# Attention: probabilities of two head groups kept, four key tiles weighed in one go

## What was changed

`probs` gets 22 slots, two groups' worth, and unit j writes slot j mod 22. A group is weighed in one go, all four tiles one after the other, 32 instructions, after units 13, 24 and 35 and at the sequence's end. `pv_done` counts groups instead of tiles, so ACT waits for it only at the first unit of a group. The counts in the other waits follow.

```diff
+    slot_of = lambda j: j % (2 * RING)
-        probs = sb("probs", [P, RING, N])
+        probs = sb("probs", [P, 2 * RING, N])
             def end_of(s):
-                act.wait_ge(pv_done, s * (GROUPS * NT) + 4)
+                act.wait_ge(pv_done, s * GROUPS + 2)
                     def read_o(g):
-                        act.wait_ge(pv_done, s * (GROUPS * NT) + (4 + NT * (g + 1)))
+                        act.wait_ge(pv_done, s * GROUPS + (g + 3))
                         act.wait_ge(exp_psum, s * UNITS + (j + 1))
-                        act.wait_ge(pv_done, s * (GROUPS * NT) + (g * NT + kt + 1))
-                        act.activation(probs[:, j % RING, 0:n], ps_exp[j % 2][:, 0:n], ACT.Exp,
+                        if j % RING == 0:
+                            act.wait_ge(pv_done, s * GROUPS + (g + 1))
+                        act.activation(probs[:, slot_of(j), 0:n], ps_exp[j % 2][:, 0:n], ACT.Exp,
                                        scale=SCALE).then_inc(exp_ready, 1)
-                    def weigh(g, kt):
-                        n = width_of(kt)
-                        fills = {hh: (f, a * n) for f, (w, heads) in enumerate(FILLS) if w == kt
-                                 for a, hh in enumerate(heads)}
-                        pe.wait_ge(exp_ready, s * UNITS + (2 + g * RING + fills[3][0] + 1))
-                        if g == 0 and kt == 0:
+                    def weigh(g):
+                        pe.wait_ge(exp_ready, s * UNITS + (2 + (g + 1) * RING))
+                        if g == 0:
                             pe.wait_ge(v_ready, s + 1)
-                        if kt == 0:
-                            pe.wait_ge(o_read, s * 4 + (g + 1))
-                        for hh in range(4):
-                            f, at = fills[hh]
-                            last = pe.matmul(ps_o[g % 2][32 * hh:32 * hh + 32, kt * P:N], v_aug[k][:, kt, 4 * g + hh, :],
-                                             probs[:, f, at:at + n], start=(kt == 0), stop=(kt == NT - 1),
-                                             tile_position=(0, 32 * hh))
+                        pe.wait_ge(o_read, s * 4 + (g + 1))
+                        for kt in range(NT):
+                            n = width_of(kt)
+                            fills = {hh: (f, a * n) for f, (w, heads) in enumerate(FILLS) if w == kt
+                                     for a, hh in enumerate(heads)}
+                            for hh in range(4):
+                                f, at = fills[hh]
+                                last = pe.matmul(ps_o[g % 2][32 * hh:32 * hh + 32, kt * P:N], v_aug[k][:, kt, 4 * g + hh, :],
+                                                 probs[:, slot_of(g * RING + f), at:at + n], start=(kt == 0),
+                                                 stop=(kt == NT - 1), tile_position=(0, 32 * hh))
                         last.then_inc(pv_done, 1)
-                    weigh_at = {g * RING + max(f for f, (w, _) in enumerate(FILLS) if w == kt) + 2: (g, kt)
-                                for g in range(GROUPS) for kt in range(NT)}
+                    weigh_at = {(g + 1) * RING + 2: g for g in range(GROUPS)}
                         if j in weigh_at:
-                            weigh(*weigh_at[j])
+                            weigh(weigh_at[j])
-                    weigh(GROUPS - 1, NT - 2)
-                    weigh(GROUPS - 1, NT - 1)
+                    weigh(GROUPS - 1)
             dve.memset(ps_o[1], 1.0).then_inc(pv_done, 1)
-            for c in range(3):
-                dve.memset(oT[:, c:c + 1], 0.0).then_inc(pv_done, 1)
+            dve.memset(oT[:, 0:1], 0.0).then_inc(pv_done, 1)
```

## What the kernel has to compute

```python
Q, K, V = jnp.split(jnp.einsum('bsi,oi->bso', x, W_qkv), 3, axis=-1)
Q, K, V = (to_heads(Q), to_heads(K), to_heads(V))      # 16 heads of 8
Q, K = (apply_rope(Q), apply_rope(K))
scores = jnp.einsum('bhqd,bhkd->bhqk', Q, K) / jnp.sqrt(8.)
scores = jnp.where(causal, scores, -jnp.inf)
out = jnp.einsum('bhqk,bhkd->bhqd', jax.nn.softmax(scores, axis=-1), V)
x = x + jnp.einsum('bsi,oi->bso', out.transpose(0, 2, 1, 3).reshape(B, S, d_model), W_o)
```

## Baseline

| | us |
|---|---|
| median of 3 runs | 2846.81 (2840.81 to 2848.97) |
| the profiled execution | 2843.61 |
| its span, first to last instruction | 2841.7 |
| PE busy | 2337.6 (82%) |
| DVE busy | 1996.4 (70%) |
| ACT busy | 1414.1 (50%) |
| POOL busy | 1258.1 (44%) |
| weighing matmuls (L867), 2048 instructions | 196.7 |

### Its profile

The page is one execution under the profiler, slowest core; times in us unless marked ns, Lnnn a source line. Parts: engine busy times, 40 slices in busy tenths (PEclk is TensorE's granted clock), DMA queues, the critical chain, the costliest instruction groups (busy, mean ns, idle before and its releaser), DMA issues. The chain is left out here.

```text
span 2841.7 us, 51583 instructions
## 1 busy us (share of the span) xinstructions
PE 2337.6 (82%) x14828; PEld 1665.2 (59%) x14828; DVE 1996.4 (70%) x5346; ACT 1414.1 (50%) x2782; POOL 1258.1 (44%) x1094
## 2 busy tenths in 40 slices
PE   6559898999999896778898899388888788898890
PEld 5435454454444454756776677266667676677670
DVE  7666666666676665778786677388887787776675
ACT  4204454455454444656665566333332767566560
POOL 3242311221131122628773555476665287745551
PEclk9759999999999997888999999699999888999995
DMA  2031122121122213411135566110000111356556
GB/s 65 15 42 28 26 35 36 25 34 32 31 29 32 36 24 83 156 49 37 43 111 171 202 218 218 52 30 22 22 15 0 37 41 41 126 180 214 201 197 178
DMA packets 140628, 222.67 MB, mean 78 GB/s; under 512 B 21327, under 2 KB 100993, under 8 KB 129884
## 3 DMA queue, kind: packets, MB, share of 16 engines
q1 hardware_dynamic: 122203, 185.46, 23.8%
q0 software_dynamic: 18176, 34.14, 3.5%
HBM read 136.75 MB, written 57.32 MB: 68 GB/s over the span
## 5 line engine op out<-in xcount | busy, mean ns | idle before, releaser
L951 DVE TENSOR_REDUCE attn_rowmax<-psum 128x1 f32<-128x512 f32 (+3 forms) x748 | 457.3, 637 | 290.5 <-PE psum L789 289.8
L733 ACT ACTIVATE attn_probs<-psum 128x512 f32<-128x512 f32 (+1 forms) x704 | 387.0, 560 | 486.5 <-PE psum L852 478.7
L787 PE MATMUL psum<-attn_ks,attn_qs 72*128 72x512 bf16 (+3 forms) x1088 | 311.2, 321 | 39.4 <-DVE attn_rowmax L951 32.4
L850 PE MATMUL psum<-attn_qs,attn_ks 75*128 75x512 bf16 (+3 forms) x1024 | 288.0, 313 | 36.7 <-issue 26.2
L1287 POOL DMA_INDIRECT experts_answers<-ffn1b_y_rows,ffn1b_out_row x156 | 155.9, 999 | 151.9 <-ACT ffn1b_y_rows L1357 111.9
L789 PE MATMUL psum<-attn_mask_qk,attn_ident_b 128*128 128x128 bf16 x1088 | 222.0, 229 | 0.0
L1287 POOL DMA_INDIRECT experts_answers<-ffn1a_y_rows,ffn1a_out_row x156 | 156.9, 1006 | 146.8 <-ACT ffn1a_y_rows L1357 108.9
L850 PEld LDWEIGHTS psum<-attn_qs,attn_ks 75*128 75x128 bf16 x1024 | 101.0, 100 | 190.1 <-ACT attn_probs L733 99.5
L649 POOL TENSOR_TENSOR attn_rstd<-attn_var_eps,minus_half 128x4 f32<-128x4 f32 x18 | 18.3, 1019 | 436.4 <-DVE attn_var_eps L928 436.4
L852 PE MATMUL psum<-attn_mask_kq,attn_ident_b 128*128 128x128 bf16 x1024 | 204.0, 225 | 0.0
L867 PE MATMUL psum<-attn_probs,attn_v_aug 128*32 128x512 f32 (+3 forms) x2048 | 196.7, 462 | 0.0
(11 more groups left out here) (424 smaller groups left out, 6430.9 us busy)
## 6 DMA issues: line engine op xcount, KB each, us to landing
ffn1a_w_ring<-experts_packed SPq DMA_DIRECT2D x39, 1026.5 KB, 5.1
ffn1b_w_ring<-experts_packed SPq DMA_DIRECT2D x39, 1026.5 KB, 5.2
attn_qs<-attn_qparts SPq DMA_DIRECT2D x216, 64.0 KB
attn_ks<-attn_kparts SPq DMA_DIRECT2D x216, 64.0 KB
ffn1a_x_in<-experts_slots SPq DMA_DIRECT2D x39, 264.0 KB, 4.8
ffn1b_x_in<-experts_slots SPq DMA_DIRECT2D x39, 264.0 KB, 4.8
gla_answers<-experts_answers SPq DMA_DIRECT2D x32, 256.0 KB, 3.1
ffn1b_h<-experts_answers SPq DMA_DIRECT2D x16, 512.0 KB, 5.5
```

The source lines that it names most:

```text
L733: act.activation(probs[:, j % RING, 0:n], ps_exp[j % 2][:, 0:n], ACT.Exp, scale=SCALE).then_inc(exp_ready, 1)
L787: pe.matmul(out, qs[k][0:K_QK, 4 * g + hh, qt * P:(qt + 1) * P], ks[k][0:K_QK, 4 * g + hh, 0:n_keys], start=True, stop=False)
L850: pe.matmul(out, ks[k][:, 4 * g + hh, kt * P:(kt + 1) * P], qs[k][:, 4 * g + hh, kt * P:N], start=True, stop=False)
L951: dve.tensor_reduce(rowmax[:, NT - 1 - w, h:h + len(heads)], score_bank(n, j)[:, 0:len(heads) * width_of(w)].rearrange("p (a c) -> p a c", ...
```

## On the chip

Change in run time: -1.2%.

The changed kernel takes 2809.71 us (median of 4 runs), the kernel before 2847.89 beside it: a ratio of 0.9878, 95% interval 0.9853 to 0.9902, or 35 us less (28 to 42); the two medians are 38 apart. The prediction was 37 us less.

What follows compares the result with a forecast made beforehand. PE (TensorE) was taken as the bound, DVE close behind. Stretches with boundary -7.6 and -19.4, turns +2, ACT's wait -4.8, clock -12, total -42; 5 given back makes -37, so 2807 us, range 2782 to 2842.

Steps and rivals of the forecast that it cites:

- the clock: TensorE's clock dips after its two rests, at unit 25 and at a loop's turn: 12 of 20 us gained.
- the turns: Loop's turn after 7 of 16 sequences: longer block hidden in idle time, sequencer possibly held, 0.3 us more each.
- unit 0 to 16: First stretch of a sequence: four weighings go, one block of 2.37 us comes after unit 13, sum 0.0 us.
- the 5 us given back for a layout by hand: Allowance of 5 us for small waits and the split's possible 0.7 us that a hand layout misses.
- the covers: After units 5, 11 and 16 old weighings hid other engines' waits: only 0.1, 0.24 and 0.39 us freed.
- ACT's second wait: Wait before each exponential, dropped on 40 of 44 units: 0.10 us at three places per sequence, -4.8 us in all.
- unit 16 to 25's score: Four weighings go, block after unit 24 fills PE's 1.23 us idle for DVE's maxima split: -1.27 us per sequence.
- unit 25 to 36: Four weighings go, block after unit 35, PE waits for DVE at units 29, 34 and 35: +0.13 us per sequence.
- unit 36 to 43: Two weighings go, no block comes, waits move rather than vanish: -1.63 us per sequence.
- boundary: Sequence's end without a loop turn: last block waits for exponential 43 and weighs more, +1.93 us, 9 of 16 sequences.
- The switch's price: Getting into and out of 32-column f32 weighing costs PE 0.24 us; a group in one go costs 2.37 us.
- Rival D: Slower: the clock falls after a block, 1.42 us per dip; one after every second block gives 2864 us; chance 15%.

Runs made afterwards that it cites:

- late block: Changed kernel with group 1's block after unit 27 instead of 24: 2873.83 us, ratio 1.0098 to the kernel before.
- the work at the turn: Changed kernel plus two useless f32 matmuls of 512 columns behind the block at every second sequence's end: 2811.90 us, ratio 0.9872.
- the best version: Changed kernel with group 0's widest tile weighed after unit 5, exponentials waited for in two steps, and two useless matmuls at the turn: 2777.28 us, ratio 0.9762.

## Looking back

### Why the prediction was right

The time came out 3 us from the forecast, and four of seven steps hold by themselves. The other three did not, and largely cancelled: the clock gave 11.5 us less than forecast and the turns 3.7 less, unit 0 to 16 gave 9.5 more, and the 5 us given back for a layout by hand cover the rest. That the sum came so near is in part luck; the covers, which carry the gain, are not. ACT's second wait, a term of its own in the forecast (-4.8), lies in the measured stretches. Per sequence, in us, at full clock but for what is said of unit 0 to 16 below:

| step | predicted | measured | times |
|---|---|---|---|
| unit 0 to 16 | 0.0 | -0.67 (-0.51 after a turn) | 16 |
| unit 16 to 25's score | -1.27 | -1.16 | 16 |
| unit 25 to 36 | +0.13 | +0.15 | 16 |
| unit 36 to 43 | -1.63 | -1.74 | 16 |
| boundary | +1.93 | +1.86 | 8 |
| turn | +0.3 | +0.83 | 7 |
| clock, in all | -12 | -0.5 | 1 |

Their sum is -9.5 - 18.5 + 2.4 - 27.8 + 14.9 + 5.8 - 0.5 = -33 us, the 33.5 that the stage lost. In the kernel before no sequence after a turn is free of a dip; -0.51 is against two with a short one (21.48 us), so the clock's -0.5 is only what is left over, and would be +0.6 with -0.67 throughout.

- *The switch's price* held: 2.38 us for a block against 2.37. So did the statement that the 42 us of pure switching don't arrive. The late block settled it: same switches, 64 us apart.
- *The covers*: o_tok, xT, the rotation of k and the split were named where they are. That POOL decides the split's length was named as a possible 0.7 us and turned out to tie group 0's block to group 1's gain. PE now waits 1.01 us at most for o_tok, as the step said that it would. Unit 0 to 16 was mis-sized by 0.67 us where both kernels run at full clock, on the good side. 0.37 to 0.48 of it is ACT's second wait, by the runs that take it out and put it back; the forecast had 0.2 for it here, in the term of its own. 0.15 more is a slip: the text frees 0.1 + 0.25 us around unit 5, and the sum takes 0.2. Small waits after the block may be what is left; I didn't trace them.
- *Two more sums* don't close as written. The boundary takes off 0.45 + 0.67 for the last pair, which pays its switch only once and costs 0.88: as written it gives +1.68, with 0.88 the +1.93, and +1.86 was measured. From unit 25 to 36, -0.72 and the three waits named give +0.30 and not +0.13, so that the hit there (+0.15) shows less than it seems to.
- *ACT's wait* was right in kind and too small: 0.58 us per sequence and 0.10 per boundary where I had 0.30.
- *The turn* was within my bounds of 0 to 1.9 and above the value that I took. The trace's record of PE's sequencer has it enter the branch 0.17 us after exponential 43's end before and 1.15 us after it now, 1.0 us after the block's start, while the block's last instruction starts 2.1 us after its first. So it was held, but not to the end: 0.83 us on the mean (5.63 to 6.46). The Trainium skill, "TensorE: Matmul & The Clock Gate", section "Architectural detail: the array is 16× 32×32, not 1× 128×128", has a queue 64 deep, by which 64 instructions would have cost nothing; they cost 0.83 us here. With eight more (the work at the turn) the branch was entered 0.16 us later still.
- *The clock* is the step that failed. "The first rest is filled, the second shrinks" was true, and the nine dips behind unit 25 went, worth 12.8 us. What I missed is that taking the weighing away from unit 5 makes a new rest, the very wait for o_tok that I had named as a cover, and that the turn's rest at 2.59 us is still long enough for its seven dips. These cost 12 us more than before in unit 0 to 16. The cover was priced as time lost and not as a rest of PE. Two of the signs that the prediction named failed with this step: PE's idle at a turn is 2.7 us in the mean and not 1.7, and the stage's clock is 0.95 and not 0.97. The others stood: 64 blocks of 2.4 us, no idle before unit 25's score, new waits for the row maxima at units 19, 29 and 35 (18, 29 and 35 were named).
- Rival D (the clock falls after a block) didn't come: in the changed kernel there is no dip behind the blocks after units 24 and 35. It had the right engine and the wrong place: the dips follow the rests, and the late block, with a rest of 2.42 us, is slower than the kernel before by 29 us.

### What to carry to other kernels

Before you merge small work into a block, ask for each piece what lies beside it: pieces that fill another engine's wait are free where they are, and the block should stand where the longest such wait is. The same block three units later cost some 60 us. Count a rest of PE twice, once as time and once for the clock behind it, and try to fill it with real work, or failing that with useless work: 14 us of matmuls into nothing cost no time that could be measured, and two of them at a loop's turn took another 5 us off the stage in the best version, though none off the changed kernel.

### What the runs showed of the hardware

- Rests of PE of 0.9 to 1.2 us amid dense work were followed by a fall to 1.2 GHz in a part of the sequences, in one run in all: three and four of 16 at 0.9 us, three at 1.0 and nine and 16 at 1.2 before unit 25's score, five to eight of 15 behind o_tok (at most 1.0 us). A rest of 0.6 us there brought none in two traces, one of 2.4 us all 16. At a turn, 2.3 to 4.1 us brought 80 falls in 84, 1.0 to 2.0 us two in seven, and 0.6 to 1.4 us none of seven at the sequence's start. The Trainium skill, "TensorE: Matmul & The Clock Gate", section "HAM oscillation — how this bites in real kernels", puts the trouble at clearly longer gaps than 1 us; the rows here show it at shorter ones.
- Going from 128-column bf16 matmuls to 32-column f32 ones and back costs 0.24 us by the rows of single weighings, and a block of ten widths bears it out (2.38 us against 2.37).
- A DVE operation of 0.18 us on 32 columns took 0.8 to 1.05 us beside POOL's of 1.16 us on 512 columns, and ended with it.
- A second semaphore wait ahead of ACT's exponential costs 0.10 us, and 0.38 us at one unit.
- The loop's turn kept PE idle for 3.4 to 4.1 us in the kernel before. Instructions handed over late before the turn are added to it in part: with a block of 32 matmul instructions in place of 16, the branch was entered 0.98 us later after exponential 43, and the turn was 0.83 us longer.
